# A decoder kernel's last cross attention as one stream of head pairs, with later values made in an earlier join

## The edit

The last cross attention becomes one block over 32 head pairs in a software pipeline; turn g does the scores of pair g+1, the queries of g+3, the weighting of g-1, the transposes of g, the output transpose of g-2 and the output projection of g-3. The two heads of a pair are scored over 64 rows each, into a bank each, in alternation. VectorE and ScalarE treat both heads in one instruction. The null value is multiplied by the output weights once and added through TensorE once a quad. Values of quads three and four are computed in the join behind the Mamba phase, stored to DRAM and loaded into the values' tile as its two slots come free. Keys are loaded as two quads' tiles of 128 rows, without zeros.

```diff
+class LaterValues:
+
+
+    def __init__(self, nc, weights, context, w_dram):
+        self.weights, self.context, self.w_dram = weights, context, w_dram
+        self.dram = nc.dram_tensor("values_dram", [NB // QB - Values.NQ, P, QB, 1024], F32)
+        self.items = [(n, b, half) for n in range(NB // QB - Values.NQ) for b in range(QB) for half in range(2)]
+
+    def weights_in(self, sp, done):
+        sp.dma_start(self.weights.tile[:, :], self.w_dram[:, 1024:3072]).then_inc(done, 16)
+
+    def staged(self, nc, ctx):
+        self.stage = ctx.enter_context(nc.sbuf_tensor("values_stage", [P, len(self.items), BANK], F32))
+        self.stored = ctx.enter_context(nc.semaphore("values_stored"))
+
+    def product(self, pe, bank, i):
+        n, b, half = self.items[i]
+        wv = self.weights.tile[:, :].rearrange("p (k n) -> p k n", k=2)
+        tok = ((Values.NQ + n) * QB + b) * T
+        for kc in range(2):
+            ins = pe.matmul(bank, self.context.tile[:, kc, tok:tok + T], wv[:, kc, half * BANK:(half + 1) * BANK], start=(kc == 0), stop=(kc == 1))
+        return ins
+
+    def keep(self, act, bank, i):
+        return act.copy(self.stage[:, i, :], bank)
+
+    def store(self, sp, i):
+        n, b, half = self.items[i]
+        sp.dma_start(self.dram[n, :, b, half * BANK:(half + 1) * BANK], self.stage[:, i, :]).then_inc(self.stored, 16)
+
+    def wait(self, eng):
...
+    def load(self, sp, n):
+        for b in range(QB):
+            src = self.dram[n - self.NQ, :, b, :].rearrange("p (h d) -> p h d", d=self.dh)
+            sp.dma_start(self.tile[:, n % self.NQ, b, :, 0:self.dh], src).then_inc(self.loaded[n % self.NQ], 16)
+
+    def wait(self, eng, n):
+        eng.wait_ge(self.loaded[n % self.NQ], 16 * QB * (n // self.NQ))
...
-class KeyHalves:
-
+class KeyTiles:
+
+
+    SLOTS = 2
 
     def __init__(self, nc, ctx, keys):
         self.keys = keys
-        self.tile = ctx.enter_context(nc.sbuf_tensor("key_halves", [P, 16, QT], F32))
-        self.loaded = [ctx.enter_context(nc.semaphore(f"key_halves_in{n}")) for n in range(Keys.NQ)]
-        self.halves = self.tile[:, :, :].rearrange("p (c e) t -> p c e t", e=2)
+        self.tile = ctx.enter_context(nc.sbuf_tensor("key_tiles", [P, self.SLOTS, Keys.NC, QT], F32))
+        self.loaded = [ctx.enter_context(nc.semaphore(f"key_tiles_in{slot}")) for slot in range(self.SLOTS)]
 
     def load(self, sp, n, c):
-        for e in range(2):
-            rows = slice(64 * e, 64 * e + 64)
-            sp.dma_start(self.tile[rows, 2 * c + e, :], self.keys.dram[n, c, rows, :]).then_inc(self.loaded[n], 16)
+        sp.dma_start(self.tile[:, n % self.SLOTS, c, :], self.keys.dram[n, c, :, :]).then_inc(self.loaded[n % self.SLOTS], 16)
 
     def start(self, sp):
-        for c in range(Keys.NC):
-            self.load(sp, 0, c)
-
-    def wait(self, eng, n=0):
-        eng.wait_ge(self.loaded[n], 32 * Keys.NC)
-
-    def clear(self, pool):
-        pool.memset(self.halves[64:128, :, 0, :], 0.0)
-        return pool.memset(self.halves[0:64, :, 1, :], 0.0)
+        for n in range(self.SLOTS):
+            for c in range(Keys.NC):
+                self.load(sp, n, c)
+
+    def wait(self, eng, n=None):
+        for m in (range(self.SLOTS) if n is None else (n,)):
+            eng.wait_ge(self.loaded[m % self.SLOTS], 16 * Keys.NC * (m // self.SLOTS + 1))
...
+                    later.weights_in(sp, q["value_weights_in"])
...
-                    if Values.NQ <= quad + 1 < NB // QB:
-                        for b in range(QB):
-                            for half in range(2):
-                                work[2 * (2 * b + half) % H + (b >= 2)] += [("v", b, half)]
...
+def last_attention_phase(nc, k, weights, keys, values, null, ternary):
+
+
+    X, ident, neghalf = k["X"], k["ident"], k["neghalf"]
+    H, dh = 16, 64
+    NC = H // 2
+    NQ = NB // QB
+    PAIRS = NQ * NC
+    scale = float(dh) ** -0.5
+    HD = H * dh
+    o_v, o_o = HD, 3 * HD
+    FIRST, LAST = -5, PAIRS + 7
+    with ExitStack() as ctx:
+        s = Scope(nc, ctx, "last")
+        W, rows = weights.W, weights.rows
+        wq = W[:, 0:HD]
+        wo = W[:, o_o:o_o + NC * C].rearrange("p (k n) -> p k n", k=NC)
+        xT = s.sb("xT", [P, 2, QT])
+        qT = s.sb("qT", [P, 3, QT])
+        nullsc = s.sb("nullsc", [P, 2, H, QB])
+        prob = s.sb("prob", [P, 3, 2, QB, T + 1])
+        pT = s.sb("pT", [P, 2, 2, QT])
+        mx = s.sb("mx", [P, 2, 2 * QB])
+        rec = s.sb("rec", [P, 2, 2 * QB])
+        osb = s.sb("osb", [P, 2, QB, P])
+        oT = s.sb("oT", [P, 2, QT])
+        pnull = s.sb("pnull", [P, 2, QB, H])
+        pnT = s.sb("pnT", [H, QT])
+        nvwo = s.sb("nvwo", [H, C])
+        res = s.sb("res", [P, QB, C])
+        stats = s.sb("stats", [P, QB, 6])
+        mv = s.sb("mv", [P, QB, 2])
+        rstd = s.sb("rstd", [P, QB])
+        names = ("a_done a_used scores_done scores_used probs_ready pt_done pt_used pv_done o_used null_used d_step d_done d_used "
+                 "dve_step pool_step mv_ready rstd_ready sums_ready sums_added x_done ").split()
+        q = {n: s.sem(n) for n in names}
+        ps = s.banks()
+        A_BANK, D_BANK = ps[:, 6, :], ps[:, 7, :]
+        score = lambda e: ps[:, e, :]
+        both_scores = ps[:, 0:2, :].rearrange("p e (b t) -> p (e b) t", b=QB)
+        turned = lambda e: ps[:, 2 + e, :]
+        weighed = lambda e: ps[:, 4 + e, 0:QB * (dh + 1)].rearrange("p (b d) -> p b d", b=QB)
+        both_weighed = ps[:, 4:6, 0:QB * (dh + 1)].rearrange("p e (b d) -> p e b d", b=QB)
+        tok = lambda b: slice(b * T, (b + 1) * T)
+        tiles_of = lambda n: [X[:, n * QB + b, :] for b in range(QB)]
+
+        pair = lambda g: g if 0 <= g < PAIRS else None
+        quad_at = lambda g, turn: (g - turn) // NC if (g - turn) % NC == 0 and 0 <= (g - turn) // NC < NQ else None
+        X_AT, N_AT, D_AT = -5, -4, NC + 2
+        a_at = {}
+
+        def numbered(key):
+            a_at[key] = len(a_at) + 1
+
+        for g in range(FIRST, LAST):
+            if g == FIRST:
+                numbered("nv")
+            if pair(g + 3) is not None:
+                numbered(("q", g + 3))
+            if quad_at(g, X_AT) is not None:
+                numbered(("x", quad_at(g, X_AT)))
+            if quad_at(g, N_AT) is not None:
+                numbered(("n", quad_at(g, N_AT)))
+            if quad_at(g, D_AT) is not None:
+                numbered(("p", quad_at(g, D_AT)))
+            if pair(g - 2) is not None:
+                numbered(("o", g - 2))
+
+        def filled(pe, key):
+
+            if a_at[key] > 1:
+                pe.wait_ge(q["a_used"], a_at[key] - 1)
+            return A_BANK
+
+        def given(act, key):
+            act.wait_ge(q["a_done"], a_at[key])
+            return A_BANK
+
+        with nc.Block(no_gpsimd_drain=True) as block:
+            @block.sync
+            def _(sp):
+                for n in range(2, NQ):
+                    for c in range(NC):
+                        sp.wait_ge(q["scores_done"], NC * (n - 2) + c + 1)
+                        keys.load(sp, n, c)
+                    sp.wait_ge(q["pv_done"], NC * (n - 1))
+                    values.load(sp, n)
+                for n in range(NQ - 2, NQ):
+                    keys.wait(sp, n)
+                    values.wait(sp, n)
+
+            @block.tensor
+            def _(pe):
+                def scores(p):
+                    n, c = divmod(p, NC)
+                    if c == 0:
+                        keys.wait(pe, n)
+                    pe.wait_ge(q["a_used"], a_at["q", p])
+                    if p:
+                        pe.wait_ge(q["scores_used"], p)
+                    for b in range(QB):
+                        for e in range(2):
+                            side = slice(e * dh, (e + 1) * dh)
+                            ins = pe.matmul(score(e)[:, tok(b)], qT[side, p % 3, tok(b)], keys.tile[side, n % 2, c, tok(b)], start=(b == 0), stop=(b == QB - 1))
+                    ins.then_inc(q["scores_done"], 1)
+
+                def weighted(p):
+                    n, c = divmod(p, NC)
+                    pe.wait_ge(q["pt_used"], p + 1)
+                    if p:
+                        pe.wait_ge(q["o_used"], p)
+                    if c == 0 and n >= Values.NQ:
+                        values.wait(pe, n)
+                    for e in range(2):
+                        for b in range(QB):
+                            ins = pe.matmul(weighed(e)[:, b, :], pT[:, p % 2, e, tok(b)], values.tile[:, n % Values.NQ, b, 2 * c + e, :], start=(b == 0), stop=(b == QB - 1))
+                    ins.then_inc(q["pv_done"], 1)
+
+                def transposed(p):
+                    pe.wait_ge(q["probs_ready"], p + 1)
+                    if p:
+                        pe.wait_ge(q["pt_used"], p)
+                    for e in range(2):
+                        for b in range(QB):
```

(256 more changed lines are left out.)

2 lines of the change are left out of this document (removed).

## The program it belongs to

```python
def _L1_xattn_ref(x, context, Wq, Wkv, null_kv, Wout, ln_scale, ln_bias):
    scale = DH ** (-0.5)                       # HEADS, DH = 16, 64
    q = _split_heads(jnp.einsum('bnd,df->bnf', x, Wq))
    kv = jnp.einsum('bmc,cf->bmf', context, Wkv)
    k, v = jnp.split(kv, 2, axis=-1)
    k, v = (_split_heads(k), _split_heads(v))
    nk = jnp.broadcast_to(null_kv[0], (b, HEADS, 1, DH))
    nv = jnp.broadcast_to(null_kv[1], (b, HEADS, 1, DH))
    k = jnp.concatenate((nk, k), axis=-2)
    v = jnp.concatenate((nv, v), axis=-2)
    q = q * scale
    sim = jnp.einsum('bhid,bhjd->bhij', q, k)
    attn = jax.nn.softmax(sim, axis=-1)
    out = jnp.einsum('bhij,bhjd->bhid', attn, v)
    out = out.transpose(0, 2, 1, 3).reshape(b, -1, INNER)
    out = jnp.einsum('bnf,fd->bnd', out, Wout)
    mu = jnp.mean(out, axis=-1, keepdims=True)
    var = jnp.var(out, axis=-1, keepdims=True)
    return (out - mu) * jax.lax.rsqrt(var + EPS) * ln_scale + ln_bias
...
x = _layernorm(x + _L1_xattn_ref(x, ctx_2048, ...), axis=-1)
x = _layernorm(x + _L1_ffn_ref(x, ...), axis=-1)
```

## Baseline

| | |
|---|---|
| median of 3 runs | 2554.52 us (2548.24 to 2554.7) |
| profiled execution | 2552.84 us, span 2551.1 us |
| TensorE (PE) busy | 2023.8 us, 79% |
| VectorE (DVE) busy | 1953.4 us, 77% |
| ScalarE (ACT) busy | 1355.3 us, 53% |
| GpSimd (POOL) busy | 1272.7 us, 50% |
| mean granted TensorE clock | 0.927 |
| VectorE's max over one head (L1022), both cross attentions together | 686 ns each, 96 times |

### Profiler output for the unedited kernel

The page is one execution under the profiler, slowest core; times in us unless marked ns, Lnnn a source line. Parts: engine busy times, 40 slices in busy tenths (PEclk is TensorE's granted clock), DMA queues, the critical chain, the costliest instruction groups (busy, mean ns, idle before and its releaser), DMA issues. The chain is left out here.

```text
span 2551.1 us, 32990 instructions
## 1 busy us (share of the span) xinstructions
PE 2023.8 (79%) x10458; PEld 1295.8 (51%) x10471; DVE 1953.4 (77%) x3701; ACT 1355.3 (53%) x2403; POOL 1272.7 (50%) x1179
## 2 busy tenths in 40 slices
PE   3888888888888886686799988888996899856653
PEld 1333333333333332575466666648885777744442
DVE  3899999999999998655898788447665656767777
ACT  4777777777777773132455555324342334324655
POOL 2999999999999998101865555020001111110001
PEclk8999999999999998787899999989887899988996
DMA  3544454444445443002000000010000001000000
GB/s 137 188 141 156 149 175 156 144 157 160 158 141 169 141 162 114 1 1 95 1 1 1 5 10 1 1 33 1 1 0 21 26 25 31 1 1 1 1 1 17
DMA packets 51811, 173.79 MB, mean 68 GB/s; under 512 B 4928, under 2 KB 6720, under 8 KB 50880
## 3 DMA queue, kind: packets, MB, share of 16 engines
q1 hardware_dynamic: 51648, 171.80, 19.9%
HBM read 161.30 MB, written 10.49 MB: 67 GB/s over the span
## 5 line engine op out<-in xcount | busy, mean ns | idle before, releaser
L759 POOL TENSOR_TENSOR m_hc<-m_h,m_rows 128x512 f32<-128x512 f32 x512 | 650.6, 1292 | 39.6 <-DVE m_h L702 20.4
L813 PE MATMUL m_ps<-m_hc,ident 128*128 128x512 f32 x1024 | 520.3, 612 | 89.3 <-POOL m_hc L759 60.1
L702 DVE TENSOR_TENSOR_SCAN m_h<-m_dA,m_ps 128x512 f32<-128x512 f32 x336 | 398.2, 1202 | 37.5 <-PE m_ps L829 33.5
L813 PEld LDWEIGHTS m_ps<-m_hc,ident 128*128 128x128 f32 x1024 | 172.7, 191 | 329.0 <-POOL m_hc L759 213.4
L779 ACT ACTIVATE m_dA<-m_dt,m_A 128x508 f32<-128x508 f32 x336 | 237.0, 715 | 69.2 <-DVE m_h L702 68.2
L749 POOL TENSOR_TENSOR m_dBu<-m_dtu,m_rows 128x512 f32<-128x512 f32 x176 | 230.8, 1311 | 2.8 <-POOLq L79 2.8
L702 DVE TENSOR_TENSOR_SCAN m_h<-m_ps,m_dBu 128x512 f32<-128x512 f32 x176 | 213.5, 1213 | 0.6 <-POOL m_dBu L749 0.4
L690 DVE TENSOR_TENSOR m_ps<-m_ps,m_rows 128x512 f32<-128x512 f32 x256 | 178.5, 697 | 16.4 <-PEq L79 3.9
L2091 PE MATMUL q_ps<-q_junk,q_bits 128*128 128x256 bf16 x837 | 112.1, 282 | 77.9 <-DVE q_junk L2131 77.1
L990 ACT ACTIVATE cross_prob<-cross_prob 128x516 f32<-128x516 f32 (+1 forms) x96 | 60.8, 633 | 188.5 <-DVE cross_prob L1032 188.5
L1320 POOL TENSOR_TENSOR cross_nullpart<-cross_prob,null_v 128x260 f32<-128x260 f32 x64 | 40.6, 635 | 239.8 <-DVE cross_osb L1013 142.4
(11 more groups left out here) (359 smaller groups left out, 4920.5 us busy)
## 6 DMA issues: line engine op xcount, KB each, us to landing
m_rows<-m_rows_dram SPq DMA_DIRECT2D x128, 1024.0 KB, 5.3
keys_dram<-X SPq DMA_DIRECT2D x32, 256.0 KB, 5.6
key_halves<-keys_dram SPq DMA_DIRECT2D x64, 128.0 KB, 2.6
X<-in_x SPq DMA_DIRECT2D x2, 1024.0 KB, 4.9
m_taps<-in_mamba_taps SPq DMA_DIRECT2D x4, 512.0 KB, 7.7
context<-in_ctx SPq DMA_DIRECT2D x1, 2048.0 KB, 14.1
w_W<-in_c_w SPq DMA_DIRECT2D x1, 2048.0 KB, 12.3
m_Wp<-in_mamba_w SPq DMA_DIRECT2D x4, 443.0 KB, 6.6
```

The lines of the kernel that those rows point to most:

```text
L702: dve.tensor_tensor_scan(h[:, g % H_SLOTS, :], decay_of(g), term_of(g), 0.0, ALU.mult, ALU.add).then_inc(q["scan_done"], 1)
L759: pool.tensor_tensor(hc[:, g % 6, :], h[:, g % H_SLOTS, :], row_of(g, 1), ALU.mult).then_inc(q["hc_done"], 1)
L813: pe.matmul(ps[:, g % MC, :], ident[:, :], hc[:, g % 6, :], start=(i < MC), stop=(i >= NK - MC)).then_inc(q["acc_done"], 1)
```

## Expected

The prediction took TensorE to bound the last cross attention inside a quad and VectorE the first join. 2554.5 - 74 (last cross attention) + 6 (join) = 2486.5 us; it predicted 2486 us, between 2458 and 2518.

## Timing with the edit

Run time went down by 3.7%.

The changed kernel takes 2458.7 us (median of four runs, 2457.7 to 2460.44) against 2554.61 us before in the same comparison: 95.9 us less, a ratio of 0.9631 with a 95% interval of 0.9616 to 0.9647. The profiled execution took 2459.38 us, its span is 2457.6 us.

The account below looks back on a forecast made before the run.

Parts of the forecast that it names:

- the price of a head pair: Last cross attention: a pair costs 6.75 + 1.28 - 1.1 = 6.9 us, so 32 pairs take 221 us.
- 6.75 us: Last cross attention, inside a quad: TensorE's pace per head pair, from the last quad's 54 us for eight pairs.
- 1.28 us: Last cross attention: the output projection, 10.27 us between quads before, stays but is spread over the pairs, per pair.
- 1.1 us off for scores whose two halves overlap: Last cross attention: two heads' 16 score records, about 2.2 us, become half by alternating array halves and banks.
- The overlap of the halves: Last cross attention scores: assumed that the array's halves overlap; 258 us for the stretch with it, 293 us without.
- Fill, drain and the work once a quad: Last cross attention: 25 us to fill and drain, about 12 us for x transposes and null products of four quads.
- The join: First join, bound by VectorE: later values, 16 pieces of 1.88 us on idle TensorE, lengthen it by about 6 us.
- The way to the other side: Last cross attention: late 256-byte value reloads and single banks stall TensorE, 10 us a pair, some 2585 us; slower 0.03.

## Afterwards

### Why the prediction was right, and where its size was off

**The main cause.** TensorE set the pace of the last cross attention before, inside a quad's later heads, and sets it after throughout the stream; the change took work and idle time from it until it ran almost without a gap. It is busy for 177.43 of 178 us in the middle of the stream, and the phase fell from 329.6 to 231.4 us, while the first join grew by 5.35 us. By runs that undid one part each: cutting the stream into a block for each quad cost 72.5 us, some 40 of them once the norms are taken off that the old blocks did among the next quad's heads (three times 10.7 us, read from the timeline and not run); making the later values in the stream again cost 29.0 us; scores over all 128 rows cost 15.7 us. The parts were measured one at a time and need not add up to 95.9 us; 40 + 29 + 16 = 85 us is most of it. The shares are known to some 5 us only: in the profiled executions the phase itself grew by 73.5, 37.7 (of which the join gave 5.35 back) and 20.8 us, and phases that the edits leave alone were some 6 us shorter. Where the rest lies is suggested by the old kernel without the norms at the head of each quad, which was 14.6 us faster: the stream spreads these norms over turns in which VectorE has time (72% busy). That this closes the sum was not run.

The trace of the kernel before shows one more idle time that the stream does not have:

```profile
1958.35 0.41 POOL L1326 PARTITION_ALL_REDUCE R<-R  x1 [5.74 <-DVE cross_osb L1013]
1966.06 1.21 POOL L1320 TENSOR_TENSOR cross_nullpart<-cross_prob,null_v 128x260 f32<-128x260 f32 x2 [7.31 <-issue]
1966.82 0.43 DVE L1009 TENSOR_TENSOR cross_otmp<-cross_ps,cross_nullpart 128x260 f32<-128x260 f32 x1 [6.94 <-POOL cross_nullpart L1320]
1970.64 1.12 PE L951 MATMUL cross_ps<-ident,cross_prob 128*128 128x128 f32 x4 [6.65 <-ACT cross_prob L990]
```

In the first quad GpSimd sums the quantised MLP's weights over the partitions, its next null value comes 7.3 us later, VectorE waits 6.94 us for it, and TensorE 6.65 us for the probabilities. In the stream the same sum stands among turns in which TensorE's longest wait is 0.51 us. What this is worth alone was not run. Nor was a stream in which VectorE takes one head at a time, as before: its 202 us of work in the old phase would be 6.3 us a pair (an estimate), more than a turn of 6.09 us, so the passes over both heads and the null value's way through TensorE are probably a condition of TensorE's pace.

**Direction and range.** The prediction was 2486 us, between 2458 and 2518; measured were 2458.7 us, less than 1 us inside the low end. The gain forecast was 68.5 us, the real one 95.9 us.

**Where the size was off: the price of a head pair.** The prediction took 6.75 us for a pair's old work, 1.28 us for its output projection, and 1.1 us off for scores whose two halves overlap: 6.9 us. A turn takes 6.09 us. For the whole phase, taken as 332 us where the trace has 329.6, 258 us were forecast and 231.4 us measured, and 32 x 0.81 = 26 us is nearly all of that miss.
- 6.75 us was 54 us of the last quad divided by eight pairs. That is not TensorE's pace: the quad's later heads run at 5.83 us a pair, and 54 - 8 x 5.83 = 7.4 us were lost in the first heads, behind norms on VectorE and the refill. The busy time beside it, 46.25 of 54 us, showed it: that is 5.8 us a pair. The old kernel without these norms, 14.6 us faster over three quads, confirms that they held TensorE up. With both heads' products in larger groups the same work takes 5.7 us (a turn with scores over all 128 rows, 6.59 us, less its projection of 0.89).
- 1.28 us was the projection of the old gap, 10.27 us for 64 records, during which the granted clock was 0.71. In the stream, at 1.00, eight records take 0.89 us, or 0.99 with the change of row mode behind them. The trace of before had that price too: behind the last quad, at 1.00, the 64 records took 7.38 us, 0.92 us a pair.
- The 1.1 us for the overlap of half-row scores was too much. It was half of 2.2 us, about twice the length that the timeline gives a group of 8 records; from start to start 16 records take 1.79 us. The scores fall from 1.79 to 1.09 us, but the changes of row mode ahead and behind take back 0.2 us, so that 0.50 us a pair is left.

So 5.70 + 0.89 - 0.50 = 6.09 us, which closes by itself, since 5.70 and 0.50 come from the same turn of 6.59 us. The first two terms were 1.05 and 0.39 us too high and the third 0.60 us too high the other way: that they partly cancelled, and left the measured time just inside the range, is luck.

Lines of the kernel before for the projection at full clock, and for half rows in its local attention:

```profile
2238.53 7.38 PE L1178 MATMUL cross_ps<-w_W,cross_oT 128*128 128x128 f32 x64 [1.51 <-PEq L79]
1306.74 1.16 PE L1700 MATMUL f_ps<-f_kT,f_qT 64*128 64x128 f32 x16
```

**The overlap of the halves was assumed, and it holds.** Sixteen records over alternating halves take 1.09 us; with one head's four products after the other's they take 1.64 us, over full rows 1.79 us. The Trainium skill, "TensorEngine Tiling (Array Packing)", Key Properties, says that tiles of the array work independently and can run their products in parallel; the 1.09 us of the alternating order agree with that. It says too that changing the tiling mode drains TensorE; the 0.1 us on either side of the scores agree with that. The assumption could have been read before: the local attention of the old kernel already alternates halves, and there 16 records over 64 rows took 1.16 us.

**Fill, drain and the work once a quad.** The prediction gave 25 us for fill and drain and 12 us for the work once a quad. Measured: transposes of x 0.45, null scores 0.87, transposes of null probabilities 0.44 and their product 1.08 us, with the groups behind them 2.9 us a quad or 11.6 us; and for fill and drain 231.4 - 32 x 6.09 - 11.6 = 24.9 us. That 25 us fit so well is partly luck: they were an estimate from a gap, and the fill to the first weighted output, 25.5 us in this execution, took 27.3 us in two other kernels with the same scores, where the granted clock rose later.

**The join.** Predicted were 31 us of products (16 x 1.88 is 30.1) and 6 us more; the trace shows 30.57 us and 5.35 us. Here too the fit is partly luck: the granted clock was 0.91, and in two executions of the same join at 1.00 the products took 27.70 us and the join 2.5 us more. Moving some 30 us of products into a phase where TensorE was idle so cost a fifth of what it freed, or less.

**The way to the other side.** The prediction feared late reloads of values in 256-byte pieces and single banks that make TensorE wait. The reloads landed in about 7 us each, those of quad three some 40 us early. The single banks cost nothing in a plain turn; with the values made in the stream as well, each turn that made some showed a wait of 0.17 to 0.26 us for the one helper bank, so there is little room left in it.

### What to carry to other kernels

Take an engine's pace from a stretch in which it runs without waits, not from a block's length divided by its items: the difference is what a stream can win, here 0.9 us of 6.75. Look for phases in which the pacing engine idles and move whole products there: some 30 us of work cost 5.35 us or less. When products use half the rows, alternate the halves product by product and keep them in one group, since the order alone was worth 15 us here and each change of mode costs about 0.1 us.

### What the runs showed of the hardware

Two things were not expected. Half-row products in a row on the same half are hardly faster than full ones, 1.64 against 1.79 us for 16 records, and the change of row mode shows as 0.1 us in the neighbouring groups. And the fill of the stream varies with the clock. From the last write of the causal attention to the first weighted output 25.5 us passed in the changed kernel: the granted clock rose from 0.50 to 1.00 some 4 us after TensorE's first product, fell back to 0.50 for about 7 us and rose again. In the kernel cut into a block for each quad, whose first products are the same, 27.3 us passed, and the clock stayed at 0.50 for about 16 us after the first product. With the two heads one after the other it stayed there for about 26 us, and 31.7 us passed, some of them because these scores are slower. What TensorE did ahead was the same in all three, a few short products between waits.
